# Smaller routing groups, weight splits spread over the attention tiles, and tile tables with tiles on partitions

**Profiler page.** One profiled execution on the slowest core, in us unless ns is written; L12 is line 12 of the kernel. 1 busy time (PEld: TensorE's weight loads), 2 busy tenths in 40 slices (PEclk: granted clock), 3 DMA queues, 4 the chain that ended last, 5 costly groups with the idle time before them and its releaser, 6 DMA issues.

```text
span 725.8 us, 17044 instructions
## 1 busy us (share of the span) xinstructions
PE 640.6 (88%) x4724; PEld 418.6 (58%) x4725; DVE 487.5 (67%) x1419; ACT 372.8 (51%) x779; POOL 332.1 (46%) x327
## 2 busy tenths in 40 slices
PE   4999999988899898987049999999999999999992
PEld 1666666666666565665026666666666566666661
DVE  3677888888888889885736555655556565555551
ACT  0589986676767666786543333333333333333330
POOL 1544576666667666673612333332333233332332
PEclk8899999999999999997569999999999999999997
DMA  6556622212222122110323333333333333323331
GB/s 209 210 197 218 234 74 75 74 38 74 75 75 66 46 74 67 46 38 31 132 66 53 60 59 48 56 58 58 58 47 55 58 58 58 53 49 58 60 38 22
DMA packets 43272, 56.71 MB, mean 78 GB/s; under 512 B 5936, under 2 KB 38576, under 8 KB 42192
## 3 DMA queue, kind: packets, MB, share of 16 engines
q0 software_dynamic: 13344, 17.97, 13.7%
q1 hardware_dynamic: 25328, 23.51, 11.8%
q10 hardware_dynamic: 4544, 14.53, 5.5%
HBM read 32.64 MB, written 23.35 MB: 77 GB/s over the span
## 4 chain that ended last, share of the span: by engine, by line
PE 25%; DMA 25%; issue 16%; POOL 10%; ACT 5%; DVE 4%; POOLq 1%; ACTq 0%; DVEq 0%; SPq 0%
DMA out<-attn,token_of 24%; PE bank L1513 10%; POOL routed_rows L1227 6%; PE bank L1540 5%; PE bank L1291 3%; POOL rot L1163 3%; ACT attn L611 2%; PE bank L1424 2%; PE bank L1405 1%; ACT rot L605 1%; PE bank L1418 1%; PE bank L1369 1%; DVE rows L897 1%; PE bank L1392 1%; ACT up_sb L534 1%
## 5 line engine op out<-in xcount | busy, mean ns | idle before, releaser
L1279 POOL DMA_INDIRECT out<-attn,token_of x71 | 110.5, 1557 | 242.5 <-DMA out<-attn,token_of 203.7
L1513 PE MATMUL bank<-up_sb,q_work 128*128 x852 | 196.8, 381 | 0.0
L1513 PEld LDWEIGHTS bank<-up_sb,q_work 128*128 128x128 f16 x852 | 83.7, 98 | 85.6 <-issue 1.7
L672 ACT ACTIVATE q_work<-bank 128x256 f16<-128x256 f32 x71 | 27.2, 383 | 165.7 <-PE bank L1291 165.7
L1540 PE MATMUL bank<-down_sb,q_work 128*128 x568 | 97.1, 273 | 1.5 <-DVE q_work L1109 1.5
L1104 DVE SCALAR_TENSOR_TENSOR attn<-bank,hid_scale,q_work 128x512 f32<-128x512 f32 x71 | 53.3, 751 | 65.1 <-PE bank L1513 65.1
L1227 POOL DMA_INDIRECT routed_rows<-rows,slot_of x64 | 71.5, 1117 | 15.7 <-issue 15.4
L1540 PE MATMUL bank<-down_small,q_work 128*128 x284 | 77.4, 273 | 0.0
L681 ACT ACTIVATE q_work<-bank,unscale 128x512 f32<-128x512 f32 x71 | 48.8, 687 | 49.8 <-PE bank L1513 49.8
L1130 DVE TENSOR_SCALAR attn<-bank,w_row,y_unscale 128x256 f32<-128x256 f32 x71 | 38.6, 544 | 46.5 <-PE bank L1540 46.5
L1540 PEld LDWEIGHTS bank<-down_sb,q_work 128*128 128x128 f16 x568 | 55.5, 98 | 23.4 <-issue 1.7
(11 more groups left out here) (156 smaller groups left out, 1224.7 us busy)
## 6 DMA issues: line engine op xcount, KB each, us to landing
rot_parts<-routed_rows SPq DMA_DIRECT2D x71, 130.0 KB, 2.1
up_sb<-w_up ACTq DMA_DIRECT2D x8, 1024.0 KB, 5.0
xin<-x SPq DMA_DIRECT2D x32, 128.0 KB, 2.2
xT<-x_t SPq DMA_DIRECT2D x32, 128.0 KB, 3.4
down_sb<-w_down ACTq DMA_DIRECT2D x8, 512.0 KB, 6.0
out<-acc SPq DMA_DIRECT2D x32, 128.0 KB, 2.4
out<-attn,token_of POOLq DMA_INDIRECT x71, 3.9
routed_rows<-rows,slot_of POOLq DMA_INDIRECT x64, 3.1
```

Source lines behind the costliest of these rows:

```text
L1279: pool.indirect_dma_start(out=out[:, :], out_offset=bass.IndirectOffsetOnAxis(ap=token_of[:, u, :], axis=0), in_=y[:, u, :], in_offset=Non ...
L1513: last = nc.tensor.matmul(dst[b][:, :], rows_T[:, b, c, :], w[:, part * PIECE:(part + 1) * PIECE], start=k == 0, stop=k == len(products) - 1)
```

**Old kernel.**

| what | before |
|---|---|
| time, median of 3 runs | 725.47 us (724.08 to 726.98) |
| time of the profiled execution | 727.65 us |
| its span | 725.8 us |
| granted TensorE clock, mean share of full speed | 0.961 |
| busy: PE / DVE / ACT / POOL | 640.6 / 487.5 / 372.8 / 332.1 us |
| last evacuation of attention (ACT L549) starts | 344.95 us |
| first transpose of the routed stage (PE L1291) starts | 370.83 us |

**Computes.**

```python
x = x + attn(layernorm(x), Wq, Wk, Wv, Wo)       # x: 2 x 2048 x 256, 16 heads, rope, phi = elu + 1, causal
x = x + ffn(layernorm(x), norm_scale, w_router, w_up, w_down)

def ffn(x, ...):                                  # 8 experts, hidden 512, top 2
    xn = rms_norm(x, norm_scale)
    scores_topk, idx = top_k(xn @ w_router.T, 2)
    weights = softmax(scores_topk)
    up = w_up[idx] @ xn                           # each token goes to two experts
    u, gate = split(up, 2)
    down = w_down[idx] @ (u * silu(gate))
    return sum(down * weights) + x
```

**Modification.**

- The routing groups are four of 4 tiles, six of 2 and four of 1, instead of seven of 4, one of 2 and two of 1. A group's scatters follow its end by a fixed number of steps (`scatters_of`).
- All 48 weight pieces are split in tiles 12 to 31, in turns of 2, 2, 3, 2, 3 pieces per tile; before, tiles 12 to 27 split two up pieces each, tiles 28 to 31 two down pieces each, and eight down pieces came behind the last tile. The scaled copy `down_small` is made on VectorE instead of ScalarE.
- The tile tables are made with a tile on each partition (128 x 8 elements instead of 128 x 568) and then spread over all partitions by two matmuls with the identity. The number of tiles per expert comes from a shift instead of comparisons. Part of the chain runs inside the step before the last.
- SyncE writes five pads and ScalarE three, instead of four each. ScalarE runs one unused Silu behind its pads. In the last group's step the one-hots come earlier on VectorE.

```diff
-        group_sizes = [RING] * ((tiles - RING) // RING) + [2, 1, 1]
+        group_sizes = [RING] * (tiles // 2 // RING) + [2] * ((tiles // 2 - RING) // 2) + [1] * RING
...
         FIRST_SPLIT = experts + 4
-        def up_pieces_of(n):
-            k = 2 * (n - FIRST_SPLIT)
-            return [k, k + 1] if 0 <= k < up_pieces else []
-        def down_pieces_of(n):
-            k = n - (tiles - 4)
-            return [2 * k, 2 * k + 1] if 0 <= k < 4 else []
-        down_low_behind = range(8, 12)
-        down_pieces_last = range(12, down_pieces)
+        splits_at = [0]
+        for k in range(tiles - FIRST_SPLIT):
+            splits_at.append(splits_at[-1] + (2, 2, 3, 2, 3)[k % 5])
+        def pieces_of(n):
+            k = n - FIRST_SPLIT
+            return list(range(splits_at[k], splits_at[k + 1])) if 0 <= k < tiles - FIRST_SPLIT else []
...
+        PADS_SP = 5
...  (sync)
-            over_tiles(step)
-            store_pads(sp, range(0, experts // 2))
+            for n in range(0, tiles + 1):
+                step(n)
+            store_pads(sp, range(0, PADS_SP))
+            step(tiles + 1)
...  (scalar: split_down_high)
-                act.wait_ge(down_high_ready, p + 1)
-                nc.scalar.activation(down_small[:, p, :], high, ACT.Copy, scale=1 / LOW_SHIFT).then_inc(down_small_ready, 1)
+            def high_piece(p):
+                if p < up_pieces:
+                    split_high(p)
+                else:
+                    split_down_high(p - up_pieces)
...  (scalar: step, the first piece ahead of evacuate_v, the others ahead of evacuate_kT)
-                for p in up_pieces_of(n)[0:1]:
-                    split_high(p)
-                for p in down_pieces_of(n)[0:1]:
-                    split_down_high(p)
+                for p in pieces_of(n)[0:1]:
+                    high_piece(p)
...
+                for p in pieces_of(n)[1:]:
+                    high_piece(p)
...  (scalar: behind the steps)
-            for p in down_low_behind:
-                split_down_high(p)
-            store_pads(act, range(experts // 2, experts))
-            for p in down_pieces_last:
-                split_down_high(p)
+            store_pads(act, range(PADS_SP, experts))
+            nc.scalar.activation(unread[:, :], minus_half, ACT.Silu)
...  (vector)
+            def take_counts():
+                dve.wait_ge(counts_psum, 1)
+                dve.wait_ge(ranks_psum, len(group_sizes))
+                link(nc.vector.tensor_copy(counts[:, :], ps_v[:, COUNTS:COUNTS + experts]))
+                nc.vector.tensor_tensor(pad_u[:, :], region_start, counts[:, :], ALU.add).then_inc(pads_ready, 1)
+                nc.vector.tensor_scalar(padded_u[:, :], counts[:, :], float(P - 1), None, ALU.add).then_inc(table_step, 1)
+                done[0] += 1
+            def tile_tables():
+                dve.wait_ge(table_step, done[0])
+                link(nc.vector.tensor_scalar(ntiles[:, :], padded_u[:, :], P.bit_length() - 1, None, ALU.logical_shift_right))
+                link(nc.vector.tensor_tensor(cum_prod[:, :, :], low_tri.rearrange("p (e f) -> p e f", e=experts),
+                                             ntiles[:, :].unsqueeze(1).to_broadcast([P, experts, experts]), ALU.mult))
+                nc.vector.tensor_scalar(next_region[:, :], ntiles[:, :], -float(P), float(region), ALU.mult,
+                                        ALU.add).then_inc(table_step, 1)
+                done[0] += 1
+                link(nc.vector.tensor_reduce(cum[:, :], cum_prod[:, :, :], AX_X, ALU.add))
+                link(nc.vector.tensor_scalar(past[:, :], cum[:, :], tile_col, None, ALU.is_le))
+                nc.vector.tensor_reduce(expert_count[:, :], past[:, :], AX_X, ALU.add).then_inc(table_step, 1)
+                done[0] += 1
+                link(nc.vector.tensor_tensor(past_n[:, :], past[:, :], next_region[:, :], ALU.mult))
+                nc.vector.tensor_scalar(of_tile[:, 0:1], expert_count[:, :], float(experts - 1), None,
+                                        ALU.min).then_inc(of_tile_ready, 1)
+                link(nc.vector.tensor_reduce(jumps[:, :], past_n[:, :], AX_X, ALU.add))
+                nc.vector.tensor_scalar(of_tile[:, 1:2], jumps[:, :], tile_row_col, float(pad_region), ALU.add,
+                                        ALU.min).then_inc(of_tile_ready, 1)
+            def spread_tables():
+                dve.wait_ge(of_tile_psum, 1)
+                nc.vector.tensor_copy(start_u, ps_T[:, P:P + routed_tiles]).then_inc(table_ready, 1)
+                nc.vector.tensor_copy(expert_u, ps_T[:, 0:routed_tiles]).then_inc(table_ready, 1)
+                nc.vector.tensor_copy(expert_f, ps_T[:, 0:routed_tiles]).then_inc(table_ready, 1)
+            def split_down_small(p):
+                dve.wait_ge(down_high_ready, p + 1)
+                nc.vector.tensor_scalar(down_small[:, p, :], down_sb[:, p, :].bitcast(F16)[:, 0:PIECE], 1 / LOW_SHIFT, None,
+                                        ALU.mult).then_inc(down_small_ready, 1)
+            def low_piece(p):
+                if p < up_pieces:
+                    split_low(p)
+                else:
+                    split_down_low(p - up_pieces)
+                    split_down_small(p - up_pieces)
...  (vector: step)
+                if n == tiles + 1:
+                    take_counts()
                 if alive(n - 2):
                     shifts(n - 2)
...
+                for p in pieces_of(n)[0:1]:
+                    low_piece(p)
                 if ended2 is not None:
                     places(ended2)
+                if n == tiles + 1:
+                    tile_tables()
...
                 if ended2 is not None:
                     weights_of(ended2)
+                if n == tiles + 1:
+                    spread_tables()
...
                     top_experts(n - 1)
+                    if n == tiles:
+                        one_hots(ended)
                     moments_second(n - 1)
+                    if n == tiles:
+                        member_rows(ended)
...
                 if alive(n):
                     state_part(n)
-                for p in up_pieces_of(n)[1:2]:
-                    split_low(p)
-                for p in down_pieces_of(n)[1:2]:
-                    split_down_low(p)
+                for p in pieces_of(n)[1:]:
+                    low_piece(p)
...  (vector: behind the steps; the old chain over 128 x 568 and the last eight pieces go)
-            dve.wait_ge(counts_psum, 1)
-            link(nc.vector.tensor_copy(counts[:, :], ps_v[:, COUNTS:COUNTS + experts]))
-            nc.vector.tensor_tensor(pad_u[:, :], region_start, counts[:, :], ALU.add).then_inc(pads_ready, 1)
-            for p in down_low_behind:
-                split_down_low(p)
...
-            link(nc.vector.tensor_tensor(past[:, :, :], tile_iota.unsqueeze(2).to_broadcast([P, NT, experts]),
-                                         cum[:, :].unsqueeze(1).to_broadcast([P, NT, experts]), ALU.is_ge))
-            nc.vector.tensor_reduce(expert_f[:, :], past[:, :, :], AX_X, ALU.add).then_inc(expert_step, 1)
...
-            for p in down_pieces_last:
-                split_down_low(p)
...  (tensor: behind the steps)
+            pe.wait_ge(of_tile_ready, 2)
+            pe.wait_ge(qT_ready, tiles)
+            for k in range(2):
+                last = nc.tensor.matmul(ps_T[:, k * P:(k + 1) * P], of_tile[:, k:k + 1].to_broadcast([P, P]), ident,
+                                        start=True, stop=True)
+            last.then_inc(of_tile_psum, 1)
             pe.wait_ge(low_ready, up_pieces + 2)
-            pe.wait_ge(table_ready, 2)
+            pe.wait_ge(table_ready, 3)
```

More of the change, by code:

```diff
@@ L117, in block_kernel @@
         at += experts
-        tile_starts = cf[:, at:at + 32]
-        at += 32
         low_tri = cf[:, at:at + experts * experts]
         at += experts * experts
-        tile_iota = cf[:, at:at + routed_tiles]
-        at += routed_tiles
+        tile_col, tile_row_col = cf[:, at:at + 1], cf[:, at + 1:at + 2]
+        at += 2
         region_start = cf[:, at:at + experts]
@@ L182, in block_kernel @@
         slot_of = sb("slot_of", [P, XRING, 2], U32)
-        spare = wo_rows[:, :, :].rearrange("p c n -> p (c n)")
-        cmp_c = spare[:, 0:experts * 32].rearrange("p (e k) -> p e k", e=experts)
         counts = sb("counts", [P, experts])
-        ntiles = sb("ntiles", [P, experts])
-        cum_prod = spare[:, dim:dim + experts * experts].rearrange("p (e f) -> p e f", e=experts)
+        padded_u = sb("padded_u", [P, experts], U32)
+        ntiles = sb("ntiles", [P, experts], U32)
+        cum_prod = sb("cum_prod", [P, experts, experts])
         cum = sb("cum", [P, experts])
[L192 to L195, removed]
+        past = sb("past", [P, experts])
+        past_n = sb("past_n", [P, experts])
+        next_region = sb("next_region", [P, experts])
+        jumps = sb("jumps", [P, 1])
+        unread = sb("unread", [P, 1])
```

(51 more changed lines are left out.)

**Effect.** The kernel now needs 1.0% more time.

The changed kernel takes 733.64 us (median of 4 runs, 732.45 to 736.12) against 726.23 us before (4 runs, 724.08 to 727.46): 1.0101 times as long, with a 95% interval of 1.0075 to 1.0127. It is slower by about 7.4 us. The profiled execution of after took 736.12 us with a span of 734.3 us, 2.5 us above its median; that of before (727.65 us) lies 1.4 us above its own. The two traces can be set side by side, though the difference of their spans, 8.5 us, is 1.1 us more than that of the medians.

A forecast was written before the change was run, and what follows sets the result against it. The path was taken to run through the attention stage (VectorE busy 8.7 of 10.2 us per tile) and the scatters in the gap behind it. Sum: -9.0 + 4 + 3 - 0.5 = about -2.5 us, so 723 us, range 716.5 to 729.5.

The forecast's parts named there:

- The gap: Between attention and routed stage: 6 of 12 scatters remain, at 1.28 us each, so 9.0 us come off the path.
- Third pieces: Attention stage, eight of twenty tiles: a third piece on VectorE ahead of the shift, 0.8 us each; costs about 4 us.
- Where the scatters went: Tiles 26, 27 and 28 scatter inside the attention stage, leaving 6 of 12 behind it; no cost there was counted.
- The additional groups: Attention stage: four more groups repeat small routing operations, each adding about 0.65 us to a tile's pitch early on; about 3 us.
- The copies: Scaled copies of the down pieces move from ScalarE (0.63 us each) to VectorE: about even, 0 to -1 us.
- The other side: VectorE-ScalarE exchange passes everything on, attention stage grows by 14 us: 730.5 us; slower had a chance of 0.22.

**Why the prediction was wrong.**

The forecast was a kernel faster by 2.5 us: 9.0 us off the gap between the attention stage and the routed stage, 4 us paid for a third weight piece in eight tiles, 3 us for four more routing groups, and 0 to 1 us back for moving the scaled copies of the down weights from ScalarE to VectorE. Measured were 733.64 us against 726.23 us.

**The main cause.** The attention stage grew by 14.6 us (tile 12 to tile 31: 210.24 against 195.60 us), more than the 8.4 us by which the gap shrank. Taken one at a time, with the other parts as they were before, the steps in which GpSimd issues four scatters instead of two cost 5.2 us, the third pieces 4.9 us, the smaller groups' operations 0.9 us and the copies on VectorE 0.7 us; that makes 11.7 us, and the remaining 2.9 us appear only when they are together. Each of these is a difference of two profiled executions. No single part explains the result: with only the regrouping taken back the kernel still took 732.41 us, and with only the split work taken back (eight pieces left out) 725.45 us, the same as before.

**The gap: right.** 9.0 us were forecast from six scatters fewer, and 8.4 us came; from the first scatter of the gap to the last, 15.47 us (349.76 to 365.23) became 6.49 (364.73 to 371.22), just these 9.0. 7.2 of the 8.4 us come with the regrouping: with the groups of before and all else changed the gap was 24.71 us instead of 17.50. The other 1.2 us are in the forecast's sum as well, since it counts the scatters that stay at 1.28 us each: before, three of the twelve took 1.26 to 1.51 us while VectorE worked on the tables and pieces, and with the groups of before and all else changed none took over 1.06 us. That VectorE's work beside them was the reason is not shown by a run of its own.

**Third pieces: right.** 4 us were forecast from 0.8 us of VectorE ahead of an operation (the shift) that ScalarE's second norm waits for; alone, with the groups of before and the copies on ScalarE, they cost 4.9 us; this holds the eight more copies that ScalarE makes in the attention stage there.

**Where the scatters went: the step that failed.** The prediction let three tiles "scatter inside the attention stage" and counted only what left the gap; where they land was put at nothing, without a reason. A smaller group ends sooner, so from tile 16 on every tile scatters two or three steps earlier, and where the group size changes these scatters meet those of the group before: three steps of the attention stage got four scatters instead of two. GpSimd issues them one every 1.3 us, and in its program order they stand ahead of an addition that ScalarE's exponentials wait for. In the step of tile 21 this addition started 2.4 us after its input was ready, and the step took 12.85 us instead of 10.20 with two scatters. The term left out measures 5.2 us, 4.8 of them about the first two of the three steps. With the scatters paced one tile per step and all else changed, the attention stage was 4.65 us shorter and the gap 7.1 us longer (24.60 us): that part of the change gains, but by these stages some 2.5 us and not 7.

The forecast had the attention stage longer by 6.5 us, the traces by 14.6. The difference of 8.1 us is 5.2 for these scatters, 1.2 for the copies (0.7 paid instead of 0.5 won), 0.9 for the third pieces and 2.9 for the parts together, less 2.1 that the groups' own operations cost less.

**The additional groups: wrong size.** 3 us were forecast for their small operations. With one tile's scatters per step and the split work of before they cost 0.9 us. The 0.65 us that a group added early in the stage does not multiply with their number: from the step of tile 25 on, groups of two and one took as long as groups of four (72.7 against 73.0 us).

**The copies: wrong sign.** They were called even, since 0.63 us on ScalarE became 0.28 us on VectorE. But VectorE's pieces stand ahead of the shift. Beside the third pieces and the small groups, taking the copies back alone brought 6.0 us of attention and a time of 728.78 us (one run). With the copies on VectorE, TensorE waited 2.03 instead of 1.40 us in the step of tile 27 and 3.22 instead of 2.81 in that of tile 30, and behind both waits the granted clock fell (0.62 over 4.5 us, 0.50 over 5.3 us), while without the copies it stayed at 1.00; an estimate from these four numbers is that some 4.4 of the 6.0 us are the lower clock. With the groups of before the same copies cost 0.7 us. Why the clock fell at tile 30 is not settled: with one tile's scatters per step TensorE waited 3.21 us at that place, and it did not fall.

**The other side.** The strongest way to a slower kernel was named as an attention stage longer by 14 us, through the exchange between VectorE and ScalarE passing everything on. The size was right, and a part of the way; the scatters and the clock were not in it. Its time, 730.5 us, lay above the stated range of 716.5 to 729.5 us, so the range left out the forecast's own strongest alternative, though a kernel slower by over 0.5% had been given a chance of 0.22.

One more part stays open. At the start of the routed stage the changed kernel is 6.2 us late, in the times 7.4 us. In the profiled executions the routed stage took 357.27 us after and 354.97 us before, and 355.15 to 357.08 us in the other kernels, spread over many tiles; no run was made to explain it.

**What to carry to other kernels.**

Work that is taken off a tail lands somewhere: look for the step in which it is issued, on which engine, and what stands behind it in that engine's order, before its removal is counted as a gain. Where two engines take turns, price a moved operation by what stands behind it, not by its length on either engine. And test the parts of a change together as well as alone: here parts of 11.7 us made 14.6 us. Without the copies the other three together cost 8.7 us, 2.3 less than one at a time, and the clock stayed at 1.00 in the last two tiles, where before had 0.56 and 0.51; the copies on top cost 6.0 us instead of 0.7, and the clock fell. Which tiles run at the lower clock can weigh as much as a moved operation.

**What the runs showed of the hardware.**

A wait of TensorE can be paid a second time by the granted clock. Three times in the changed kernel a wait of 2.0 to 3.2 us was followed by a stretch of 4 to 5 us granted at 0.50 to 0.62; matmuls of the same form and number took 4.32 us across such a stretch and 2.72 us at full clock, behind a wait of 1.40 us. Not every wait of this length was: behind 3.21 us in the kernel with one tile's scatters per step, and behind 2.81 us in that with the copies on ScalarE, the clock stayed at 1.00.

Some small VectorE operations lasted until the GpSimd operation beside them was over. In the changed kernel the product of two 128 x 2 tiles took 1.19 us from 307.34 on, beside an addition on GpSimd from 307.25 to 308.51, but 0.16 us from 239.40 on, beside a scatter; a float16 copy took 0.28 us alone and 0.81 us from 301.92 on, beside an addition from 301.40 to 302.58. Not all did: finding the index of a maximum took its 0.16 us at 241.71, beside an addition from 241.61 to 242.88. The Trainium skill, "SBUF — State Buffer", section "SBUF: two separate sides", says that VectorE and GpSimd share a pair of ports which one of them holds for a whole instruction, where VectorE runs in a two-port mode, or reads two inputs from SBUF beside a GpSimd operation that reads SBUF too; these rows agree with that.
